# Expert outputs stored by token, combined from plain rows

### What does this kernel compute?

```python
x = x + _L0_xattn_ref(_layernorm(x), ctx_512, ...)
x = x + _L0_ffn_ref(_layernorm(x), Wg, W1, W2, W3)
x = x + _L1_xattn_ref(_layernorm(x), ctx_512, ...)
x = x + _L1_ffn_ref(_layernorm(x), w_gate_up, w_down)

def _L0_ffn_ref(x, Wg, W1, W2, W3):
    scores = jnp.einsum('btd,ed->bte', x, Wg)
    topk_s, topk_i = jax.lax.top_k(scores, 2)
    probs = jax.nn.softmax(topk_s, axis=-1)
    ...
    for e in range(E):
        h = silu(jnp.einsum('btd,hd->bth', x, W1[e])) * jnp.einsum('btd,hd->bth', x, W2[e])
        y = y + w[..., e:e + 1] * jnp.einsum('bth,dh->btd', h, W3[e])
    return y
```

### What was edited?

The outputs are no longer stored in slot order. A third column group in the routing product (`tok_of`, 16 more matmuls) gives each slot its choice plus one, and `dest` is choice x 800 + batch x 100 + token, with an empty slot going to row 0 of a region that nobody reads. GpSimd stores each block by an indirect DMA to those rows, four steps behind its gathers, and waits for the store before to land. The combine's rows are then plain, and SyncE loads them once all stores have landed. Two of the fold weights are loaded after them, and the order of `weigh` and `dve_fold` on VectorE changes.

```diff
@@ -166,9 +166,9 @@
         trib = sb("trib", [T, T], BF16)
         onesb = sb("onesb", [T, T], BF16)
         probs = sb("probs", [T, 4, B])
-        slots = sb("slots", [T, TOPK, B], U32)
         blk_e = sb("blk_e", [1, NBLK], I32)
         rows = sb("rows", [128, NBLK], U32)
+        dest = nc.alloc_sbuf_tensor_at("dest", [128, NBLK], U32, offset=TABLE_AT)
         wg = [sb("wg_raw", [128, KC, NE])] + [sb(f"wg_{n}", [128, KC, NE], F32R) for n in ("hi", "lo")]
         m_sb = [sb(f"m_sb{i}", [128, 2, R1]) for i in range(2)]
         mgc = sb("mgc", [128, 2])
@@ -251,9 +251,10 @@
         blk_of = at("blk_of", [T, TOPK * B], ROUTE_AT + 4000)
         pos_of = at("pos_of", [T, TOPK * B], ROUTE_AT + 3872)
         row_b = at("row_b", [128, NBLK], ROUTE_AT + 2304)
+        row_f = at("row_f", [128, NBLK], ROUTE_AT + 2432)
         at_pos = at("at_pos", [T, TOPK * B, 128], FQ_AT, BF16)
         in_blk = at("in_blk", [T, TOPK * B, NBLK], FQ_AT + 8 * D, BF16)
-        tok_of = at("tok_of", [T, TOPK * B, 2 * NBLK], FQ_AT + 8 * D + 2 * TOPK * B * NBLK, BF16)
+        tok_of = at("tok_of", [T, TOPK * B, 3 * NBLK], FQ_AT + 8 * D + 2 * TOPK * B * NBLK, BF16)
         PREP_AT = MOE_AT + 4 * D
         SETS = [3 * UPS, 2 * UPS + FI]
         NTILE = UT + DT
@@ -367,7 +368,7 @@
         ctx_scratch = nc.dram_tensor("ctx_scratch", [B, 128, ROWS], F32, kind="Internal").ap()
         x_scratch = nc.dram_tensor("x_scratch", [B * T, D], F32, kind="Internal").ap()
         xn_scratch = nc.dram_tensor("xn_scratch", [B * T, D], F32, kind="Internal").ap()
-        ys_scratch = nc.dram_tensor("ys_scratch", [NBLK * 128, D], F32, kind="Internal").ap()
+        ys_scratch = nc.dram_tensor("ys_scratch", [(TOPK + 1) * B * T, D], F32, kind="Internal").ap()
         w1_scratch = nc.dram_tensor("w1_scratch", [128, KC, 2 * FI], BF16, kind="Internal").ap()
         w2_scratch = nc.dram_tensor("w2_scratch", [128, IC, D], BF16, kind="Internal").ap()
         sc_scratch = nc.dram_tensor("sc_scratch", [2, 2 * FI + D], F32, kind="Internal").ap()
@@ -390,8 +391,7 @@
         FFNW = C["kr"]
         OUTS_READY = A["oh"]
         XSTORED, XLOADED, MOVED, MOVED_LAST = A["x2"], A["x"], E["w12"], W["scst"]
-        YGS = [W[f"yg{i}"] for i in range(3)] + [E["xs0"], E["xs1"]] + [W[f"yg{i}"] for i in range(3, 6)]
-        YGS_FROM = [0] * 3 + [16 * NBLK // 2] * 2 + [0] * 3
+        YGS = [W[f"yg{i}"] for i in range(6)] + [W["lt0"], W["lt1"]]
         FOLDQ = [C["fq0"]] * 3 + [A["wctx"], A["wwkv"], A["wwq"], A["wwo"], E["consts"]]
         XS, W3S = [E["xs0"], E["xs1"]], [E["w30"], E["w31"]]
 
@@ -597,6 +597,7 @@
             a = n % 2 * SETS[0] + i * UPS
             return PLAIN[n // 2 % 2][:, a:a + w]
 
+        YGS_FROM = [0] * 6 + [16 * sum(len(parts(m, wraw)) for m in range(j, B + 1, 2) if m not in (2, 3)) for j in range(2)]
         OUTS = [sem("out_stored0"), sem("out_stored1")]
         block = top.enter_context(nc.Block())
 
@@ -679,11 +680,7 @@
                 wait(sp, E["yps"], i - 1)
                 sp.dma_start(W3R[i % 2][:, :], w3_d[bass.ds(e, 1)].rearrange("o p n -> (o p) n")).then_inc(W3S[i % 2], 16)
 
-            def store_block(i):
-                sp.wait_ge(E["yb"], i + 1)
-                sp.dma_start(ys_scratch[i * 128:(i + 1) * 128], YB[i % 2][:, :]).then_inc(E[f"ys{i % 2}"], 16)
-
-            sp.wait_ge(E["route"], 2)
+            sp.wait_ge(E["route"], 1)
             load_block(0)
             load_block(1)
             for i in range(2, NBLK):
@@ -692,14 +689,27 @@
                 if i == 4:
                     sp.dma_start(kr_raw[:, :, :], krt_d).then_inc(C["kr"], 16)
                 load_block(i)
-                store_block(i - 2)
+
+            def load_foldq(k):
+                sp.dma_start(FQR[k][:, :, :], foldq_d[k]).then_inc(FOLDQ[k], 16)
+
+            def load_rows(b):
+                for k in range(TOPK):
+                    at = ((k + 1) * B + b) * T
+                    sp.dma_start(YG[TOPK * b + k][:, :], ys_scratch[at:at + T]).then_inc(YGS[b], 16)
+
             sp.wait_ge(E["ups"], NBLK)
-            for k in range(3, 5):
-                sp.dma_start(FQR[k][:, :, :], foldq_d[k]).then_inc(FOLDQ[k], 16)
-            store_block(NBLK - 2)
-            store_block(NBLK - 1)
-            for k in range(5, NP1):
-                sp.dma_start(FQR[k][:, :, :], foldq_d[k]).then_inc(FOLDQ[k], 16)
+            for k in range(3, 6):
+                load_foldq(k)
+            sp.wait_ge(E["yps"], NBLK)
+            for j in range(2):
+                sp.wait_ge(E[f"ys{j}"], 16 * NBLK // 2)
+            for b in range(B // 2):
+                load_rows(b)
+            load_foldq(NP1 - 2)
+            for b in range(B // 2, B):
+                load_rows(b)
+            load_foldq(NP1 - 1)
             sp.dma_start(cosr[:, :, :], cos_d).then_inc(C["cs"], 16)
             sp.dma_start(sinr[:, :, :], sin_d).then_inc(C["cs"], 16)
 
@@ -720,9 +730,6 @@
                 if i >= NP1 - 2:
                     sp.wait_ge(C["pt"], RT * B)
                 sp.dma_start(FPR[i][:, :, :], foldp_d[i]).then_inc(O[f"fp{i % 4}"], 16)
-
-            for j in range(2):
-                sp.wait_ge(E[f"ys{j}"], 16 * NBLK // 2)
 
             def store_ctx(n, g):
                 cols = group_cols(g)
@@ -842,9 +849,18 @@
                 kb = slice(k * B, (k + 1) * B)
                 pool.tensor_tensor(tok_of[:, kb, NBLK:2 * NBLK], in_blk[:, kb, :],
                                    route[:, RT_BID:RT_BID + B, None].broadcast_to((T, B, NBLK)), ALU.mult).then_inc(E["cast_pad"], 1)
+            pool.tensor_copy(tok_of[:, 0:B, 2 * NBLK:3 * NBLK], in_blk[:, 0:B, :]).then_inc(E["cast_pad"], 1)
+            pool.tensor_tensor(tok_of[:, B:KB_, 2 * NBLK:3 * NBLK], in_blk[:, B:KB_, :], in_blk[:, B:KB_, :], ALU.add).then_inc(E["cast_pad"], 1)
+
+            def store_block(i):
+                pool.wait_ge(E["yb"], i + 1)
+                if i > 0:
+                    pool.wait_ge(E[f"ys{(i - 1) % 2}"], 16 * ((i - 1) // 2 + 1))
+                pool.indirect_dma_start(ys_scratch, bass.IndirectOffsetOnAxis(ap=dest[:, i:i + 1], axis=0),
+                                        YB[i % 2][:, :], None).then_inc(E[f"ys{i % 2}"], 16)
 
             pool.wait_ge(E["xnst"], 16 * B)
-            pool.wait_ge(E["route"], 3)
+            pool.wait_ge(E["route"], 2)
             pool.wait_ge(W["mul"], TURNED[B + 1])
             for i in range(NBLK):
                 if i == 2:
@@ -854,13 +870,12 @@
                 wait(pool, E["xtp"], i - 1)
                 pool.indirect_dma_start(XB[i % 2][:, :], None, xn_scratch,
                                         bass.IndirectOffsetOnAxis(ap=rows[:, i:i + 1], axis=0)).then_inc(XS[i % 2], 16)
-
-            for j in range(2):
-                pool.wait_ge(E[f"ys{j}"], 16 * NBLK // 2)
-            for b in range(B):
-                for k in range(TOPK):
-                    pool.indirect_dma_start(YG[TOPK * b + k][:, :], None, ys_scratch,
-                                            bass.IndirectOffsetOnAxis(ap=slots[:, k, b:b + 1], axis=0)).then_inc(YGS[b], 16)
+                if i == 4:
+                    pool.wait_ge(E["route"], 3)
+                if i >= 4:
+                    store_block(i - 4)
+            for i in range(NBLK - 4, NBLK):
+                store_block(i)
 
             def rope(n, j, part):
 
@@ -1142,7 +1157,7 @@
             act_sub(B - 1)
             act_add(B)
             act_sub(B)
-            act.wait_ge(E["route"], 2)
+            act.wait_ge(E["route"], 1)
             act.wait_ge(E["xnst"], 16 * B)
             act.wait_ge(E["w12"], 16 * NE)
             act_whi(act, 0, 0)
@@ -1162,7 +1177,7 @@
             for i in range(NP1):
                 if i + 1 < NP1:
                     act_fold_m(act, i + 1, (i + 1) % 2)
-                if i == NP1 - 2:
+                if i == NP1 - 3:
                     lnc_std(act, 0)
                 act_fold_n(act, i, i % 4)
                 if i == 1:
@@ -1287,7 +1302,7 @@
 
         def pe_htp(pe, i):
             if i == 0:
-                pe.wait_ge(E["cast_pad"], 7)
+                pe.wait_ge(E["cast_pad"], 9)
             wait(pe, E["h"], i + 1)
             wait(pe, E["ht"], i)
             for c in range(len(FC)):
@@ -1586,10 +1601,15 @@
             for kb in range(TOPK * B):
                 if kb % 4 == 0:
                     pe.wait_ge(E["picked"], 3 + kb // 4)
-                last = pe.matmul(PS[:, 3, 0:2 * NBLK], at_pos[:, kb, :], tok_of[:, kb, :], start=(kb == 0), stop=(kb == TOPK * B - 1))
+                last = pe.matmul(PS[:, 3, 0:2 * NBLK], at_pos[:, kb, :], tok_of[:, kb, 0:2 * NBLK], start=(kb == 0), stop=(kb == TOPK * B - 1))
+            last.then_inc(E["ranks"], 1)
+            pe.wait_ge(E["cast_pad"], 7)
+            for kb in range(TOPK * B):
+                last = pe.matmul(PS[:, 0, 0:NBLK], at_pos[:, kb, :], tok_of[:, kb, 2 * NBLK:3 * NBLK],
+                                 start=(kb == 0), stop=(kb == TOPK * B - 1))
```

(37 more changed lines are left out.)

### What did one profiled run look like?

The page is one execution under the profiler, slowest core; times in us unless marked ns, Lnnn a source line. Parts: engine busy times, 40 slices in busy tenths (PEclk is TensorE's granted clock), DMA queues, the critical chain, the costliest instruction groups (busy, mean ns, idle before and its releaser), DMA issues.

```text
span 798.4 us, 12007 instructions
## 1 busy us (share of the span) xinstructions
PE 676.3 (85%) x4229; PEld 542.2 (68%) x4235; DVE 510.6 (64%) x1041; ACT 416.1 (52%) x779; POOL 249.6 (31%) x276
## 2 busy tenths in 40 slices
PE   0789999861899999999398999999999799799975
PEld 0588777651777777769296888978887387566542
DVE  3886677366565665625768777467775535677684
ACT  2604466444465565533228777468786532455543
POOL 2000642133132222107306747228373001122232
PEclk9988899775899999999599999999999999999997
DMA  8563943398667556569410133222368962111000
GB/s 249 207 231 110 328 122 85 106 387 310 226 204 249 166 170 192 170 223 291 127 31 5 58 83 76 62 49 62 93 195 222 367 229 74 53 54 40 14 14 30
DMA packets 80988, 119.09 MB, mean 149 GB/s; under 512 B 40649, under 2 KB 61053, under 8 KB 77345
## 3 DMA queue, kind: packets, MB, share of 16 engines
q1 hardware_dynamic: 77793, 109.80, 42.8%
q0 software_dynamic: 3136, 8.53, 4.2%
HBM read 97.24 MB, written 27.62 MB: 156 GB/s over the span
## 4 chain that ended last, share of the span: by engine, by line
PE 53%; issue 15%; DVE 12%; ACT 7%; POOL 5%; DMA 5%; ACTq 1%; SPq 0%; DVEq 0%; POOLq 0%
PE PS L148 12%; PE PS L150 11%; PE PS L149 11%; PE PS L1302 3%; PE PS L1363 3%; PE PS L1479 3%; POOL wraw L898 3%; PE PS L1664 3%; ACT w_hi L951 2%; DMA raw<-wkv_in 2%; DMA yg<-ys_scratch,slots 2%; PE PS L1687 1%; PE PS L1346 1%; DVE xt_lo L1720 1%; POOL yg L862 1%
## 5 line engine op out<-in xcount | busy, mean ns | idle before, releaser
L898 POOL TENSOR_TENSOR wraw<-wraw,rinv 128x361 f32<-128x361 f32 (+1 forms) x104 | 80.6, 788 | 104.8 <-DVE rinv L1883 104.0
L1726 DVE TENSOR_TENSOR w_lo<-w,w_hi 128x1408 fp32r<-128x1408 f32 x40 | 64.8, 1621 | 39.4 <-ACT w_hi L951 39.4
L1040 ACT ACTIVATE wraw<-PS,nmx 128x361 f32<-128x361 f32 (+1 forms) x104 | 58.6, 565 | 23.4 <-DVE nmx L1890 20.8
L1890 DVE TENSOR_REDUCE nmx<-PS 128x1 f32<-128x361 f32 (+1 forms) x104 | 54.5, 527 | 22.5 <-PE PS L150 22.0
L926 POOL TENSOR_TENSOR wraw<-gs,us 128x352 f32<-128x352 f32 (+1 forms) x28 | 26.7, 955 | 133.7 <-ACT gs L1217 106.4
L855 POOL DMA_INDIRECT xb<-xn_scratch,rows x20 | 35.0, 1751 | 103.2 <-PE PS L1274 100.1
L1893 DVE TENSOR_TENSOR pt_lo<-PS,pt_hi 128x384 fp32r<-128x384 f32 (+1 forms) x104 | 55.3, 532 | 14.3 <-ACT pt_hi L1046 13.3
L951 ACT CAST w_hi<-w 128x1408 fp32r x40 | 54.7, 1369 | 18.2 <-issue 9.9
L148 PE MATMUL PS<-w_hi,xt_hi 128*128 128x352 f32 x160 | 56.9, 356 | 6.0 <-DVE xt_lo L1720 5.8
L1479 PE MATMUL PS<-ident,wraw 128*128 128x128 f32 x312 | 51.9, 275 | 4.8 <-POOL wraw L898 2.8
L1302 PE MATMUL PS<-w,ht 128*128 128x512 f32 (+1 forms) x120 | 54.9, 593 | 0.6 <-DVE ht L1738 0.6
(11 more groups left out here) (274 smaller groups left out, 1854.8 us busy)
## 6 DMA issues: line engine op xcount, KB each, us to landing
w<-w_in SPq DMA_DIRECT2D x20, 768.0 KB, 5.7
w<-w_in SPq DMA_DIRECT2D x8, 1408.0 KB, 11.3
fq_raw<-foldq_in SPq DMA_DIRECT2D x6, 1088.0 KB, 8.1
cx_raw<-tile_scratch SPq DMA_DIRECT2D x6, 1024.0 KB, 5.1
ys_scratch<-yb SPq DMA_DIRECT2D x20, 256.0 KB, 5.7
ctx_scratch<-ctxo SPq DMA_DIRECT2D x24, 192.0 KB, 1.9
fp_raw<-foldp_in SPq DMA_DIRECT2D x6, 640.0 KB, 5.2
wraw<-wup_in SPq DMA_DIRECT2D x12, 256.0 KB, 4.3
```

The costliest lines, as they stand in the source:

```text
L898: pool.tensor_tensor(P1[slot][0:rows, 0:NK], P1[slot][0:rows, 0:NK], rinv[0:rows, jj, t:t + 1].broadcast_to((rows, NK)), ALU.mult).then_in ...
L1040: act.activation(P1[weights_slot(m, t)][r, 0:NK], PS[r, scores_bank(m, t), 0:NK], ACT.Exp, bias=nmx[r, jj, t:t + 1], accum_out=rsum[r, jj, ...
L1726: dve.tensor_tensor(WL[which][:, :], w12_of(dve_wlo.e, which), WH[which][:, :].bitcast(F32), ALU.subtract) \
L1890: dve.tensor_reduce(nmx[r, jj, t:t + 1], PS[r, scores_bank(m, t), 0:NK], AX.X, ALU.max, negate=True).then_inc(C["max"], 1)
```

### How long did it take before?

| | |
|---|---|
| median of 3 runs | 797.82 us (792.22 to 800.08) |
| the profiled execution | 800.24 us, span 798.4 us |
| TensorE matmul busy | 676.3 us, 85% |
| VectorE busy | 510.6 us, 64% |
| ScalarE busy | 416.1 us, 52% |
| GpSimd busy | 249.6 us, 31% |
| DMA | 119.09 MB, mean 149 GB/s |

### Faster or slower?

The kernel now needs 1.5% more time.

The changed kernel is slower. It takes 807.54 us (median of 6 runs, 805.9 to 811.78) where the kernel before took 795.85 us in the same runs: a ratio of 1.0146, 95% interval 1.0116 to 1.0175, or about 11.7 us. Its profiled execution took 810.37 us, with a span of 808.6 us and a mean granted clock of 0.92 (before: 0.936).

A forecast was written before the change was run, and what follows sets the result against it. The prediction took TensorE to run dry waiting for the combine before the second attention's queries. From 797.8 us it took 9.5 (10.4 gained, 1 added for clock, 2 taken off), giving 788 us, range 781 to 797.

The forecast's parts named there:

- 10.4 us gained: Between last expert block and second attention's first queries: queries start near 386 us instead of 396.37, 10.4 us gained.
- 1 more: On TensorE in the same stretch: 1 us added to the gain for the better clock.
- 2 less: 2 us taken off for one batch weighed later among the queries, VectorE being busy, and for the added routing step.
- the folds end near 380 us: On TensorE before the second attention: the folds end first, near 380 us, with fold remainders, normalises, rope and keys after.
- the fourth batch weighed 11 us sooner: In the combine: eight plain row loads land by 367 to 370 us, so the fourth batch is weighed about 11 us sooner.
- its landing near 361 us: End of the block loop: the last indirect store, issued at about 356.5 us, lands near 361, some 3.5 us later than before.
- The indirect stores cost the block loop nothing: In the block loop: 18 of 20 indirect stores, 1.69 us each on GpSimd and 4.8 us to landing, are hidden.
- The way to slower that the forecast had named: Slow-landing stores hold up output buffers or last store, 0.5 to 1 us per block: about 808 us; slower by over 1%: 0.11.

### Why was the prediction wrong?

The forecast was 788 us, 781 to 797, most likely faster; measured were 807.54 us, 1.46% slower than before. (The forecast's terms, 10.4 us gained, 1 more and 2 less, make 9.4 us and not the 9.5 it took off; that changes nothing.)

**The main cause was in the diff and was not priced: two weight loads moved behind the combine's rows.** The change issues the weights of the last two folds after the wait for all block stores, the last of them behind all 16 row loads, on one queue of SyncE. The forecast took from this only that rows come sooner, and let the folds end near 380 us all the same. Measured: of the eight weights, the seventh was sent for at 364.38 us and used at 376.35, the eighth at 372.52 and used at 387.71; TensorE waited 12.6 us for the two. With those two loads issued ahead of the wait for the stores, and nothing else touched, the kernel took 795.56 us instead of 807.54 (0.9988 instead of 1.0146 of the kernel before). With only the first of the two moved it took 805.78 us, and TensorE waited 12.6 us for the other alone.

What made them late is a DMA system that stood nearly idle and was then full. From 356 to 364 us, waiting for two stores, it was 0.21 and 0.35 busy, against 0.79 and 1.01 before. The step that would have shown it is a sum of bytes: 16 row loads of 200 KB and two weight loads of 1088 KB, 5.5 MB in all, had to pass after 361.3 us, and the DMA engines moved some 250 GB/s there, so the last of them could not land before about 361.3 + 22 = 383 us, by this estimate. That rate could be read ahead of the change: the kernel before moved 299, 266 and 244 GB/s in the three stretches from 364 to 376 us. The folds needed the weight by about 372: before, the last one was first used at 374.27 us, and the folds now start 2.4 us sooner. It came at 387.7: the eighth load took 15.1 us to land among rows, tables and stores of other tiles, where the median of such loads before was 8.1 us.

The Trainium skill, "DMA: Bandwidth & Descriptors", section "Issuing engines are not separate DMA queues", says that DMAs of all issuing engines run on the same 16 DMA engines and interleave. The trace agrees as far as it goes: an indirect store that GpSimd issued while three of SyncE's weight loads were under way took 8.33 us to land, and the next one, with those loads landed, 3.17 us.

**The wait turned into a clock cost too.** TensorE ran dry at 368.9 us, and its granted clock was 0.50, the 1.2 GHz level, from 372 to 400; a matmul of a fold's second product took up to 421 ns instead of 275, and the second products of the last two folds 7.0 us together instead of 3.7. The kernel before fell to half clock too, but with less work in it: its clock was 0.51 from 390 to 400 us, with TensorE busy for 6.13 us of the ten, against 9.00 in the changed kernel, and 1.00 from 400 to 410, against 0.56. The forecast had added 1 us for a better clock. What the clock costs by itself, apart from the waits, no run took. The Trainium skill, "TensorE: Matmul & The Clock Gate", section "HAM oscillation — how this bites in real kernels", describes this pattern, a wait for DMA that makes the next group of matmuls start at half clock; the trace agrees, with a clock of 0.50 when the matmuls go on at 376.35 us.

**A second cost was seen but underpriced: the order on VectorE.** The forecast took off 2 us for one batch weighed later among the queries and for the routing together. With only the old order of weighing and fold remainders put back, the changed kernel took 801.82 us; with the two loads first as well, 791.72 us instead of 795.56. So it costs 3 to 6 us. Two parts of it are in the traces: a fold remainder stands behind a batch that hasn't landed (1.9 us of wait, with the clock at half from within it), and the second half's norm comes 15.2 us after the first query matmul instead of 11.7 before, with 4.6 us of wait by TensorE (both numbers with the loads first).

**The gain on the rows was oversized, and the weight loads compete with it.** The forecast had the fourth batch weighed 11 us sooner. Counted from the copy of the last block's output, it was weighed 26.4 us later before (354.42 to 380.83) and 23.1 us later in the changed kernel (351.98 to 375.11). With the old order on VectorE put back it was 21.1 us (349.47 to 370.59), and with the two weight loads first as well 25.1 us (347.51 to 372.62). So in the order on VectorE that the kernel before has, the rows gain 5.3 us while the weight loads are late, and 1.3 us once these go ahead: what goes first delays the other. In the changed kernel VectorE has no time to spare either, being busy for 3.93 and 3.90 us of each 4 from 368 to 376.

The rows themselves come faster, but the last store lands later. The forecast put that at 3.5 us and its landing near 361 us, which 361.3 seems to bear out, but by then the blocks had ended 2.4 us sooner: measured from the copy's start to the landing it is 9.3 us in the changed kernel (351.98 to 361.3) and 12.2 us with the old order and the loads first (347.51 to 359.7), against 3.15 us before, so 6 to 9 us. Each indirect store waits for the one before, and in the changed kernel the one before landed in 8.33 us beside three weight loads. No run took that wait away, so its share of the time is not known.

**What was right.** The indirect stores cost the block loop nothing, as forecast: 1.07 us each on GpSimd, landing in 5.3 us (median), hidden behind the blocks. The way to slower that the forecast had named, stores that hold up the output buffers, did not occur; that its 808 us is close to the measured time is coincidence. The routing's extra products did not delay the first gather: from GpSimd's first product for the routing (`tok_of`) to the first token gather it is 5.3 us in the changed kernel (189.2 to 194.5) and 5.2 us before (186.8 to 192.0).

**What was not forecast at all** is a gain in the loop: 5.2 us less from first to last output (132.9 instead of 138.1). It is as large as the 4.4 us that the change is worth once the other two costs are undone, so the loop can account for all of that gain and little is left for the combine; this is a sum over profiles, and no run took the loop's part alone.

### What carries over to other kernels?

Where one queue issues both what must wait and what need not, everything written behind the wait inherits it: put loads that are ready ahead of it, knowing that they take DMA time from what comes behind, and when an order of loads changes, add up the bytes that must pass between the wait's end and the first use. A gain forecast on one wait holds only if the stream that hid it stays fed; check each of the consumer's inputs, above all those that the diff merely reorders. Before interleaving work that waits for data with work that frees another engine's banks, ask what the second does when the data is late.

### What did the runs show of the hardware?

- Half clock is kept long after the wait that it follows. In the changed kernel the granted clock was 0.50 from 372 us to 400 us, with a second wait of 5.1 us in it, and with TensorE busy for 9.00 of the 10 us from 390. With the loads first, the clock fell at about 366.1 us, in a wait of only 1.9 us (365.0 to 366.93), and stayed at 0.50 to 390, while TensorE was busy for 9.38 and 8.24 us of each 10 from 370 on, with no wait above 1.2 us. It rose again during the query matmuls, which began at 386.44.
- Plain loads move at different rates. From 352 to 356 us, with fold weights and a store under way, the changed kernel moved 412 GB/s at a DMA share of 1.01; from 376 to 380 us, with rows, tables and weights, 261 GB/s at 1.03. Rows of 2 KB for 100 partitions may be the reason; no run took them alone.
- Of the blocks of the kernel before, some take 7.2 us and the others, mostly every second one, 7.5 to 7.9 us; those of the changed kernel take 7.2 us each. In the long ones ScalarE stands idle for 0.63 to 1.02 us ahead of its first weight copy, where it is 0.18 us in the changed kernel, and the profile shows nothing that it waits for. The long blocks are there too in the kernel before with its stores on GpSimd (138.7 us for the loop) and in none of the kernels with indirect stores (132.9 us in each). What in the change removes it stays open.
